# First table made beside the preparation, edge weights beside GAT1, T1/T2 messages on ScalarE

**Profiler page.** One profiled execution on the slowest core, in us unless ns is written; L12 is line 12 of the kernel. 1 busy time (PEld: TensorE's weight loads), 2 busy tenths in 40 slices (PEclk: granted clock), 3 DMA queues, 4 the chain that ended last, 5 costly groups with the idle time before them and its releaser, 6 DMA issues. The chain is left out here.

```text
span 4341.5 us, 46781 instructions
## 1 busy us (share of the span) xinstructions
PE 2487.1 (57%) x11645; PEld 1919.2 (44%) x11645; DVE 2022.1 (47%) x4676; ACT 1257.2 (29%) x2379; POOL 2637.3 (61%) x2653
## 2 busy tenths in 40 slices
PE   3447777321455648877754477874478773333334
PEld 1334444220455536666643356663356662333332
DVE  3158888720344544444424456654356662222224
ACT  0145555121212109988820112320022220000001
POOL 0277777037777607777717777716777724777770
PEclk7567877655555555555555567765567775555556
DMA  1245554123444412222202234412234421111110
GB/s 30 86 135 141 138 143 130 33 63 73 125 137 135 129 47 58 52 51 50 48 11 72 68 105 124 131 53 71 63 106 124 119 75 29 24 24 24 24 23 8
DMA packets 251205, 334.55 MB, mean 77 GB/s; under 512 B 89793, under 2 KB 144965, under 8 KB 250964
## 3 DMA queue, kind: packets, MB, share of 16 engines
q1 hardware_dynamic: 159444, 199.67, 14.6%
q0 software_dynamic: 91520, 131.96, 14.2%
HBM read 278.08 MB, written 53.31 MB: 76 GB/s over the span
## 5 line engine op out<-in xcount | busy, mean ns | idle before, releaser
L545 POOL DMA_INDIRECT x_all<-table,src_i x1760 | 1722.8, 979 | 1071.6 <-POOLq L142 536.3
L303 POOL DMA_INDIRECT x_all<-table,src_i x880 | 909.5, 1033 | 498.5 <-issue 267.6
L699 PE MATMUL ps<-x_all,arena 128*128 128x272 f32 (+1 forms) x1760 | 566.3, 484 | 211.6 <-DVE arena L969 116.6
L699 PEld LDWEIGHTS ps<-x_all,arena 128*128 128x128 f32 x1760 | 402.1, 290 | 348.5 <-DVE x_all L933 164.3
L699 PE MATMUL ps<-work,arena 128*128 128x130 f32 x1760 | 407.2, 381 | 158.4 <-DVE x_all L969 135.8
L627 PE MATMUL ps<-arena 128*128 x2640 | 368.4, 272 | 187.7 <-DVE x_all L804 134.0
L355 PE MATMUL ps<-arena 128*128 128x128 f32 x880 | 205.1, 427 | 395.4 <-DVE arena L395 395.4
L699 PEld LDWEIGHTS ps<-work,arena 128*128 128x128 f32 x1760 | 326.1, 261 | 227.8 <-DVE x_all L969 198.9
L627 PEld LDWEIGHTS ps<-arena 128*128 128x128 bf16 x2640 | 270.1, 103 | 291.4 <-issue 215.1
L355 PEld LDWEIGHTS ps<-arena 128*128 128x128 f32 x880 | 190.4, 328 | 411.4 <-issue 411.4
L749 ACT ACTIVATE work<-x_all,score 128x65 f32<-128x65 f32 x880 | 221.8, 336 | 424.8 <-PE ps L699 377.4
(11 more groups left out here) (280 smaller groups left out, 3449.7 us busy)
## 6 DMA issues: line engine op xcount, KB each, us to landing
arena<-onehots SPq DMA_DIRECT2D x110, 512.0 KB
x_all<-table,src_i POOLq DMA_INDIRECT x2640
arena<-dst_in_block SPq DMA_DIRECT2D x110, 256.0 KB
onehots<-arena SPq DMA_DIRECT2D x55, 512.0 KB, 2.6
arena<-onehots_turned SPq DMA_DIRECT2D x110, 256.0 KB
onehots_turned<-arena SPq DMA_DIRECT2D x55, 256.0 KB, 3.6
arena<-ea_in SPq DMA_DIRECT2D x440, 32.0 KB
score<-flags SPq DMA_DIRECT2D x104, 32.0 KB
```

The lines of the kernel that those rows point to most:

```text
L303: pool.indirect_dma_start(out=xa[:, n, 0:D], out_offset=None, in_=table, in_offset=bass.IndirectOffsetOnAxis(ap=src_i[:, n:n + 1], axis=0) ...
L545: pool.indirect_dma_start(out=xr[:, n % (held * G), 0:width], out_offset=None, in_=table, in_offset=bass.IndirectOffsetOnAxis(ap=src_i[:, ...
L699: nc.tensor.matmul(ps[:, STEP_BANK + n % BANKS, 0:W], oh[:, s % 2, j * P:(j + 1) * P], row, start=True, stop=True).then_inc(done, 1)
```

**Starting point.**

| what | value |
|---|---|
| median of 3 runs | 4346.18 us (4344.62 to 4352.48) |
| the profiled execution | 4343.51 us, span 4341.5 us |
| TensorE products / weight loads busy | 2487.1 us (57%) / 1919.2 us (44%) |
| VectorE busy | 2022.1 us (47%) |
| ScalarE busy | 1257.2 us (29%) |
| GpSimd busy | 2637.3 us (61%) |

**Computes.**

```python
# layer 0: two GAT convolutions, 8 heads of 32, then 1 head of 64
h = (x @ W).reshape(n, heads, out_ch)
al_s = jnp.einsum('nhc,hc->nh', h, a_s)
al_d = jnp.einsum('nhc,hc->nh', h, a_d)
e = jax.nn.leaky_relu(al_s[src] + al_d[dst], NEG_SLOPE)
...   # softmax over the edges of one dst: alpha
out = jax.ops.segment_sum(h[src] * alpha[:, :, None], dst, num_segments=n)
# layer 2: two transformer convolutions, 2 heads of 64
alpha = jnp.einsum('ehc,ehc->eh', q[dst], k[src]) / jnp.sqrt(C)
...   # softmax over the edges of one dst: a
out = jax.ops.segment_sum(a[:, :, None] * v[src], dst, num_segments=n).mean(axis=1) + x @ ws + bs
# layer 3: two weighted sums over the edges, with the weights of the edges
h_low  = relu(segment_sum(w_low[:, None]  * (x @ W_low)[src],  dst))
h_high = relu(segment_sum(w_high[:, None] * (x @ W_high)[src], dst))
...
x = layernorm(x + layer(x))
```

**Modification.** Three parts. The loads of the edges, x, edge weights and first weights are asked for in one block beside the constants; W1 gets its attention columns there, so that one product of 272 columns replaces the two dense passes. The preparation's block also holds the turning of x, the 25 products (in TensorE's program between the preparation's), ScalarE's copies of them, and all stores. The edge weights by step move into GAT1 as `EdgeWeights`, ahead of TensorE's and VectorE's first work there. In T1 and T2 ScalarE makes the messages of both heads.

```diff
-                    def second_head(s):
+                    def both_heads(s):
...
                         for j in range(G):
                             n = s * G + j
-                            last = nc.scalar.activation(messages[:, s % 2, j, X1:2 * X1], xr[:, n % (held * G), :], ACT.Copy,
-                                                        scale=sc[:, n, 1:2])
-                        last.then_inc(second_ready, 1)
+                            for h in range(2):
+                                last = nc.scalar.activation(messages[:, s % 2, j, h * X1:(h + 1) * X1], xr[:, n % (held * G), :], ACT.Copy,
+                                                            scale=sc[:, n, h:h + 1])
+                        last.then_inc(messages_ready, 1)
...
-                        if dot:
-                            if s >= 2:
-
-                                dve.wait_ge(done, (s - 1) * G)
-                            V.tensor_tensor(messages[:, s % 2, :, 0:X1], here(s), sc[:, s * G:(s + 1) * G, 0:1].to_broadcast([P, G, X1]),
-                                            ALU.mult).then_inc(messages_ready, 1)
...
         with nc.Block() as block:
+            @block.sync
+            def _(sp):
+                for dst, src in ((raw_i[:, 0, :], a["dst"]), (raw_i[:, 1, :], a["src"]),
+                                 (xs[:, :, 0:D], a["x"].rearrange("(k p) d -> p k d", p=P)), (ew_raw, a["ew"])):
+                    sp.dma_start(dst, src).then_inc(loaded.sem, 16)
+                for dst, src in ((W1[:, 0:F], a["L0_gnn_W1"]),
+                                 (att1[:, 0, :], a["L0_gnn_a1_src"].partition_broadcast(D)),
+                                 (att1[:, 1, :], a["L0_gnn_a1_dst"].partition_broadcast(D))):
+                    sp.dma_start(dst, src).then_inc(weights_in, 16)
...
         with nc.Block() as block:
+            @block.sync
+            def _(sp):
+                sp.wait_ge(steps_ready, 1)
+                for dst, src in ([(dst_dram.rearrange("(c p) e -> p c e", p=SP), dstT_steps), (rows_dram, rows.rearrange("p n s -> p (n s)"))]
...
+                    sp.dma_start(dst, src).then_inc(stored.sem, 16)
+
+                sp.wait_ge(rows_taken, KN)
+                sp.dma_start(table0.rearrange("(k p) d -> p k d", p=P), row0[:, :, 0:F + HEADS]).then_inc(stored.sem, 16)
+                stored.base += 16 * 8
+                sp.wait_ge(stored.sem, stored.base)
...
+                def take_rows(n):
+                    i, nj = batches[n]
+                    for k in range(i, i + nj):
+                        act.wait_ge(row_out, k + 1)
+                        nc.scalar.copy(row0[:, k, :], ps[:, 6 + k % 2, 0:F + 2 * HEADS]).then_inc(rows_taken, 1)
...
+                dve.wait_ge(rows_taken, KN)
+                al_src, al_dst = row0[:, :, F:F + HEADS], row0[:, :, F + HEADS:F + 2 * HEADS]
+                v[V.tensor_tensor(own0, al_src, al_dst, ALU.add)]
...
+                turn(0)
                 pe.wait_ge(to_pe.sem, to_pe.base + 1)
...
                 last.then_inc(from_pe.sem, 1)
+                turn(1)
+                multiply(0)
                 pe.wait_ge(to_pe.sem, to_pe.base + 2)
...
+                turn(2)
+                multiply(1)
+                turn(3)
                 pe.wait_ge(to_pe.sem, to_pe.base + 3)
...
+                multiply(2)
                 pe.wait_ge(to_pe.sem, to_pe.base + 4)
...
+                for n in range(3, len(batches)):
+                    if n + 1 < len(batches):
+                        turn(n + 1)
+                    multiply(n)
...
-        dense([xw], [V1], al)
-        dense([xw], [W1], row0[:, :, 0:F])
...
-        acc = attend(table0, HEADS, tab0, HID, HEAD_CHUNKS)
+        acc = attend(table0, HEADS, tab0, HID, HEAD_CHUNKS, beside=EdgeWeights)
```

More of the change, by code:

```diff
@@ L402, in aggregate, with attend @@
             return acc
-        def attend(table, H, tab, hid, chunks, first=None, keep=False):
+        def attend(table, H, tab, hid, chunks, first=None, keep=False, beside=None):
             dot = hid is None
@@ L479, in attend @@
             messages_ready, done, summed = sem_take("messages_ready"), sem_take("step_multiplied"), sem_take("step_summed")
[L480 removed]
+            weights_in = sem_take("weights_taken")
             bent, scores_out, scores_in = sem_take("scores_bent"), sem_take("scores_turned"), sem_take("scores_taken")
@@ L600, in _ @@
                             load_flags(n[0] + 1)
+                    if beside is not None:
+                        beside.sync(sp)
                     if keep:
@@ L702, in _ @@
                     bank_read_by = [None]
+                    if beside is not None:
+                        beside.tensor(pe)
                     if first is not None:
@@ L771, in _ @@
                         if what == "messages" and dot:
-                            second_head(n)
+                            both_heads(n)
                         if what == "sums" and dot and n[1] is not None:
-                            second_head(n[1])
+                            both_heads(n[1])
                         if what == "messages" and not two:
@@ L919, in messages_of @@
                             onehots(s)
-                        if dot:
-                            if s >= 2:
-                                dve.wait_ge(done, (s - 1) * G)
-                            V.tensor_tensor(messages[:, s % 2, :, 0:X1], here(s), sc[:, s * G:(s + 1) * G, 0:1].to_broadcast([P, G, X1]),
-                                            ALU.mult).then_inc(messages_ready, 1)
-                        elif two:
+                        if two and not dot:
                             at = here(s)[:, :, 0:F]
@@ L977, in _ @@
                         dve.nop().then_inc(parted, 1)
+                    if beside is not None:
+                        beside.vector(dve)
                     V.memset(factors, 1.0)
@@ L1237, in build @@
         next_i = view(msg, 2 * T, T).bitcast(I32)
[L1239 to L1244, removed]
         s_idx = view(arena, 0, S)
@@ L1249, in build @@
         k_edge = view(arena, 460, KN)
-        with nc.Block() as block:
+        F = HEADS * HID
+        W1 = wbuf[0:D, 0:F + 2 * HEADS]
+        att1 = view(x_all, 0, 2, F)[0:D]
+        t1 = view(x_all, 512, 2, F)[0:D]
+        ew_raw = view(arena, 10384, 2, T)
+        fill_ready, weights_in = sem_take("fill_ready"), sem_take("first_weights_in")
+        with nc.Block() as block:
+            @block.sync
[7 more added lines that the diff above has]
+                    sp.dma_start(dst, src).then_inc(weights_in, 16)
+                sp.wait_ge(fill_ready, 1)
+                for dst, src in ((next_i[0:P - 1, :], a["dst"][1:P, :]), (next_i[P - 1:P, 0:T - 1], a["dst"][0:1, 1:T])):
+                    sp.dma_start(dst, src).then_inc(loaded.sem, 16)
+                loaded.base += 16 * 6
+                sp.wait_ge(loaded.sem, loaded.base)
             @block.gpsimd
@@ L1264, in _ @@
             def _(dve):
+                v = Vector(dve)
+                V.memset(next_i, NPAD).then_inc(fill_ready, 1)
                 V.memset(zeros, 0.0)
                 V.memset(xs[:, :, D:X1], 1.0)
+                dve.wait_ge(weights_in, 48)
+                v[V.tensor_tensor(t1, att1, W1[:, 0:F].unsqueeze(1).to_broadcast([D, 2, F]), ALU.mult)]
+                V.tensor_reduce(W1[:, F:F + 2 * HEADS], t1.rearrange("p a (h c) -> p (a h) c", c=HID), AX, ALU.add)
         pool_done.base += 1
@@ L1272, in build @@
         rows_dram = nc.dram_tensor("rows", (HEADS, 3 * S), F32).ap()
-        sel_dram = nc.dram_tensor("tile_of_steps", (P, S), F32).ap()
+        tiles_dram = nc.dram_tensor("tiles", (1, S), I32).ap()
+        ew_dram = nc.dram_tensor("ew_by_step", (P, S, 2), F32).ap()
+        table0 = nc.dram_tensor("table0", (NPAD, HEADS * HID + HEADS), F32).ap()
         raw_f = view(arena, 512, 2, T)
@@ L1279, in build @@
         rawT = view(x_all, 0, 2 * C, P)[0:TP]
-        wide = view(x_all, 1100, C, S)[0:TP]
+        wide = view(x_all, 26200, C, S)[0:TP]
         ones = view(x_all, 3000, P)
@@ L1294, in build, with table_parts @@
         place, bank = view(x_all, 16500, S)[0:1], view(x_all, 17000, S)[0:1]
-        with nc.Block() as block:
+        tiles_i = view(x_all, 12000, S).bitcast(I32)
+        tab_at, own_at = 12320, 12120
+        def table_parts(width):
+            return arena[:, tab_at:tab_at + KN * 3 * HEADS // 2].bitcast(BF16)[:, 0:KN * 3 * width].rearrange("p (k f) -> p k f", k=KN)
+        row0 = view(arena, 1500, KN, F + 2 * HEADS)
+        xT = view(arena, 8400, 2, 512)[0:D]
+        batches = [(i, min(4, KN - i)) for i in range(0, KN, 4)]
@@ new lines, in build, with _, take_turned @@
+        nodes_turned, nodes_in = sem_take("nodes_turned"), sem_take("turned_nodes_taken")
+        row_out, rows_taken = sem_take("row_product"), sem_take("row_taken")
+        steps_ready = sem_take("steps_ready")
```

(129 more changed lines are left out.)

1 line of the change is left out of this document (removed).

**Predicted.** The prediction took the start's serial chain up to GAT1's first gather as the bound: 89 us sooner there, zero give or take 10 us for T1 and T2, so 4257 us, 8 times in 10 between 4238 and 4272.

**Outcome.** New time over old: 0.9735, so faster.

The changed kernel takes 4232.03 us (median of 4 runs, 4229.55 to 4238.61) against 4347.73 us (4 runs, 4344.62 to 4352.48): 115.7 us less, ratio 0.9735 with a 95% interval of 0.9718 to 0.9752.

The account below looks back on a forecast made before the run.

Parts of the forecast that it names:

- 89 were forecast: Start of the kernel: GAT1's first gather was to come near 99.3 us instead of 188.38, 89 us sooner.
- One block after another: Start before the change: stores, edge weights, weights' load, two dense passes and copies fill 67.78 to 175.84 us.
- Products in TensorE's gaps delay the preparation by 2 us: Start: twelve of the 25 table products fit mostly into the preparation's gaps, delaying it by an estimated 2 us.
- Thirteen products with their turns stay behind, 17 us: Start: thirteen table products with their transposes run behind the preparation, an estimated 17 us before the table's store.
- 99.3 us: GAT1's first gather time as forecast: 67.8 + 2 + 17 + 12.5, the last from the table's store to the gather.
- The edge weights hide behind GAT1's first gathers: Start of GAT1: edge weights made beside it hide behind the first gathers and are caught up.
- the second one: T1 and T2 with all messages on ScalarE: no net change was counted, give or take 10 us.
- count zero, give or take 10 us: Net forecast for T1 and T2, ScalarE's added cost set against VectorE's saved time.
- ScalarE's price: T1 and T2: ScalarE 2.03 to about 4.06 us a group, limiting last groups by 0.4, about 2 at chunk starts.
- some of that back: T1 and T2, earlier stretch without gather waits: VectorE's saved 0.69 us a group offsets part of ScalarE's cost; no total given.
- nothing moves: T1 and T2 while gathers set the pace: moving the messages to ScalarE changes no time there.
- the strongest way to the other side: T1 and T2: all 110 groups' messages late by 2.03 us, 223 us, ending near 4480; no chance of its own given.

**Why the time fell by 116 us, and why 89 were forecast.**

The main cause is the start. Making the first table beside the preparation lets the first gather of GAT1, the first stage, begin at 95.6 instead of 188.4 us, and with this part of the change alone the kernel took 4244.6 us against 4335.3, 90.7 us less. The forecast had 89 us here, so this step was right in its size, though not in all of its terms:

- One block after another (stores, edge weights, loads, two dense passes) fills the time up to the table's store: right. Between the preparation's last step on VectorE and the request for the table's store lay 95.8 us before and 4.1 us now. In the kernel before, the two dense passes alone take 54 of them (117.8 to 171.6).
- Products in TensorE's gaps delay the preparation by 2 us: they did not. The preparation's last product was out at 64.9 us instead of 67.8. In the profiles of five kernels with products in the gaps this was at 63.9 to 67.3 us, in those of three without at 67.1 to 67.8. The clock has a part in it, and it scatters: the same eight products of 448 columns took 3.27 us at a granted clock of 1.00 (the higher of TensorE's two levels, 2.4 GHz) and, in another kernel with the same work ahead of them, 6.34 us at 0.50.
- Thirteen products with their turns stay behind, 17 us: they took some 9.5 us (64.8 to 74.4). They ran at a granted clock of 1.00, four in 2.4 us; the forecast had priced four at 3.75, from a stretch at 0.50. And they were not on the path: the last row was ready at 74.4, but SyncE asked for the table's store at 82.2, behind VectorE's last steps (to 78.0) and the small stores, which the forecast had run beside the products. From there the first gather took 13.4 us instead of the 12.5 forecast. So it is in part luck that 99.3 us came near 95.6: too long a time for the products stood in for steps that were left out.
- The edge weights hide behind GAT1's first gathers: right. In a block of their own they put the first gather 16.7 us later, and GAT1 itself was not shorter for it.

With all 25 products behind the preparation the first gather came 3.9 us later, and with the table's store asked for ahead of the small stores 1.0 us sooner (3.4 counted from the preparation's end). So most of the start's gain is the work between the blocks that is gone or merged, and little of it the use of TensorE's gaps.

The step that failed is the second one: the two stages of the transformer layers, T1 and T2, "count zero, give or take 10 us". They gave 24.1 us (664.5 to 650.1 and 674.4 to 664.7), and the messages alone, in the kernel before, 21.7 us. The forecast named both sides and mis-sized them. ScalarE's price was right in kind: in the last groups it is the limit, 3.9 us a group instead of 3.64, and at the chunks' starts TensorE waits up to 2.9 us for it. But TensorE's whole wait for messages stayed as it was, 29.5 us against 29.7, since before it had waited 20.6 us for those that VectorE made.

The term that was mis-sized is what VectorE's product costs, 0.69 us a group: the forecast let its loss give "some of that back" and put no number on it. With a product of the same shape put back at the same place, its result unused, the two stages took 29.1 us more. The cost showed in two places (their sum is over 24 us, since the end of T2, behind its additions, is 2.5 us longer now):

- Behind the last gather, some 17 us of the 24. The additions left there in T1 took 0.61 us each (39.5 us for 65) instead of 0.71 (51.0 us for 72). In all three profiles with the product on VectorE, 72 additions were left behind the last gather of either stage, and in all five without it 64 to 66. The forecast read the last groups alone, where ScalarE takes over.
- In the gathers themselves, some 9 us, where the forecast had that nothing moves. They set the pace up to the last one, and in T1 and T2 they took 851.5 us in all before, 842.3 in the changed kernel, and 852.7 with the unused product. Before, 51 of the 880 took over 1 us, 36 of them beside one of VectorE's products; in the changed kernel 14 did. What links the two is not shown.

Beside this stands TensorE's clock. In T1's stretch of 210 us the granted share of 2.4 GHz rose from 0.70 to 0.79, and fell to 0.72 with the unused product back. The 1,760 products of the sums took 345.9 us instead of 407.2, and 410.1 with the unused product, while TensorE's waits for VectorE's additions went the other way (178.9, 135.8 and 145.1 us). The Trainium skill (TensorE: Matmul & The Clock Gate, What's actually happening) says that the clock is gated by how busy TensorE has been of late. The trace neither bears this out nor denies it: at the higher clock TensorE did more instructions of T1 in the stretch (922 against 899) in less busy time (149.35 against 162.32 us). Why the clock rises without VectorE's product, and how much of the 17 us is the clock's, stays open.

The Trainium skill (Trainium Architecture — The Big Picture, The five engines, in one table) advises against simple arithmetic on ScalarE, per element up to about three times slower than VectorE. The trace agrees on the cost, 2.03 us against 0.69 for one head's messages of a group. The move still paid, since ScalarE mostly worked ahead: of the 110 groups TensorE waited for its messages 18 times, 29.5 us in all. So the strongest way to the other side, all 110 groups late by ScalarE's additional 2 us, did not come about.

**What to carry to other kernels.**

An operation is to be priced by what waits for it and what runs beside it, not by which engine is fuller: three times the time on ScalarE, which works ahead, was cheaper here than 0.69 us a group on VectorE, with which TensorE's products and the gathers got longer. Such a stage has to be read over the whole way from its last gather to its last addition, not in its last groups alone, and its gathers have to be read too. Prices are to be taken from rows at the clock that the new place will have: four products took 3.75 us at 0.50 and 2.4 us at 1.00. Where a start is a chain of blocks, the large gain is in merging the blocks and dropping passes; how finely the work is then placed into gaps, and which store is asked for first, was worth 1 to 4 us each here, about as much as the 3.4 us by which the preparation's last product scatters.

**What the runs showed of the hardware.**

The requests for four stores of flags took SyncE 2.73 us with the table's store behind them and 6.15 us with it ahead, so in these two kernels the time to ask for a store went with what was under way. Beside a VectorE product of 128x520 elements GpSimd's gather instructions often took longer: 36 of 133 such gathers took over 1 us in T1 and T2 of the kernel before, and 15 of the other 747. The stage of the layer with edge features, whose program was the same in all eight profiles, took 682.4 us in one of them and 660.3 to 665.3 in the other seven: GpSimd's gather instructions themselves took longer there (456.8 us in all, against 438.8 in the kernel before). A single profile can thus be off by 17 us in one stage, which only the medians and the other profiles showed.
